# Self attention and FFN of a perceiver layer: from two batches and two FFN steps to a pipeline over four row tiles

### What does this kernel compute?

```
# self attention: 16 query heads, 8 key heads, 64 wide; rope on q and k
att = einsum('bhqd,bhkd->bhqk', q, k) / 16
att = 50 * tanh(att / 50);  masked causally;  softmax
x = x + (att @ v) @ Wo
# FFN: 512 -> 1408 -> 512
qx, sx, sc = quantise(x)            # one scale per row, fp8 steps
g = qx * sx @ Wg.T * sc;  u = qx * sx @ Wu.T * sc      # Wg, Wu: fp8 steps with a scale per row of W
t = silu(g) * u
x = x + (quantise(t) @ Wd.T, with its scales)
```

### What was edited?

The self attention and FFN of a row tile become steps of a pipeline over the four tiles, i = 0 to 3, and each engine's program is a list of such steps. Tile 0's norm moves into the cross attention of tile 3, its projections ahead of the last cross output projection. Queries are written once, rotated keys are summed on POOL and written twice, so a contraction is 64 deep; the two query heads of a key head are two products in the upper and the lower 64 rows of the PE array. A unit of scores is 4 blocks of 128 x 128 for two heads, in two banks; tiles 0 and 2 (first of a batch) have two units, tiles 1 and 3 four. v is 66 wide instead of 96. The gate is scaled by one DVE operation out of PSUM. Rounding uses ACT for the magnitude and two fused DVE operations in place of DVE, POOL, DVE. The FFN of a tile no longer waits for all of self attention.

The core of the diff (the rest renames, moves buffers and lists the same kind of steps for POOL, ACT and DVE):

```diff
+        def pe_scores(i, u):
...
+            ps = [take(("s", i, u, r)) for r in range(REP)]
+            ends = [None, None]
+            for n, (kh, kt) in enumerate(unit_blocks(i, u)):
+                for r in range(REP):
+                    h = slice(r * AD, (r + 1) * AD)
+                    ends[r] = T.matmul(ps[r].t[:, n * P:(n + 1) * P], kT[kt % 3][h, kh * P:(kh + 1) * P],
+                                       qT[i % 2][h, kh * P:(kh + 1) * P], start=True, stop=True, tile_position=(r * AD, 0))
...
+        def dve_gate_scale(i, c):
...
+            V.scalar_tensor_tensor(g[c % 2][:, 0:n], ps.t[:, 0:n], xs[:, 3:4], wsg[:, o:o + n], ALU.mult, ALU.mult).then_inc(ps.read[0], 1)
...
+        def act_t_magnitude(i):
...
+            for o, blocks in THALF:
+                e = slice(o * P, (o + blocks) * P)
+                act.inc(A.activation(t[:, e], t[:, e], ACT.Copy, scale=ts[:, 1:2]))
+                A.wait_ge(act.sem, act.n)
+                A.activation(tm[:, e], t[:, e], ACT.Abs, scale=2.0 ** 20).then_inc(s_tmag, 1)
...
+        def dve_t_round(i):
...
+                dve.inc(V.scalar_tensor_tensor(t[:, e], tm[:, e], ROUND, t[:, e], ALU.max, ALU.add))
+                V.wait_ge(dve.sem, dve.n)
+                V.scalar_tensor_tensor(tq[:, e], tm[:, e], ROUND, t[:, e], ALU.max, ALU.subtract).then_inc(s_tq, 1)
...
             for ti in range(NT):
                 pe_cross(ti)
-            pe_output_projection(NT - 1)
-            T.wait_ge(s_identb, 1)
-            for b in range(B):
-                pe_self(b)
-            for step in range(NT // TU):
-                pe_ffn(step)
+            pe_project_queries(0, 0)
+            pe_project_queries(0, 1)
+            pe_project_keys(0)
+            pe_project_values(0)
+            pe_output_projection(NT - 1)
+            pe_project_transposes(0)
+            pe_h_transpose(("shT", 1), s_hN_s, 1)
+            pe_scores(0, 0)
+            pe_scores(0, 1)
+            pe_project_queries(1, 0)
+            pe_project_queries(1, 1)
+            pe_values(0, 0)
+            pe_project_keys(1)
+            pe_values(0, 1)
+            pe_project_values(1)
+            pe_project_transposes(1)
...
+            pe_scores(2, 0)
+            pe_scores(2, 1)
+            pe_ffn_in(0)
+            pe_attention_out(1)
+            pe_values(2, 0)
+            pe_project_queries(3, 0)
+            pe_values(2, 1)
+            pe_project_queries(3, 1)
+            pe_project_keys(3)
+            pe_attention_out(2)
+            pe_project_values(3)
+            pe_project_transposes(3)
+            pe_ffn_out(0)
+            pe_scores(3, 0)
+            pe_scores(3, 1)
+            pe_ffn_in(1)
+            pe_values(3, 0)
+            pe_scores(3, 2)
+            pe_values(3, 1)
+            pe_scores(3, 3)
+            pe_ffn_out(1)
+            pe_values(3, 2)
+            pe_values(3, 3)
+            pe_ffn_in(2)
+            pe_attention_out(3)
+            pe_ffn_out(2)
+            pe_ffn_in(3)
+            pe_ffn_out(3)
...
+            act_x_magnitude(1)
+            act_attention_out(2)
...
+            dve_ffn_in(2)
+            dve_attention_out(3)
+            dve_t_top(2)
+            dve_attention_add(3)
+            dve_x_norm(3)
+            dve_t_round(2)
...
-            SP.wait_ge(*ot_at["xo", NT - 1].read)
+            SP.wait_ge(*ot_at["xo", NT - 1].done)
```

More of the change, by code:

```diff
@@ L36 @@
 ASCALE = 256.0 ** -0.5
-VW = 96
+VW = 66
 FI = 1408
@@ L201, in build @@
-        tri = m.put("tri", [P, P])
-        rden = [m.put(f"rden{i}", [P, 2 * REP]) for i in range(2)]
[L203 to L217, removed]
+        px = [m.put(f"px{i}", [P, 8 * P]) for i in range(3)]
@@ L490, in pe_ffn @@
-        def pe_ffn(step):
-            tis = [step * TU + u for u in range(TU)]
-            for u, ti in enumerate(tis):
-                ps = take(("xq", ti))
-                T.wait_ge(s_xq, ti + 1)
+            ps = take(("so", i))
+            if i == 0:
+                T.wait_ge(ld["wao"], 16)
+            for n in range(2):
+                T.wait_ge(*at["yT", i, n].read)
+            matmuls([(ps.t[:], [(yT[:, k * P:(k + 1) * P], wao[:, k * D:(k + 1) * D]) for k in range(8)])]).then_inc(ps.done[0], 1)
@@ new lines, in pe_ffn_in @@
+        def pe_ffn_in(i):
+            ps = take(("xq", i))
+            T.wait_ge(s_xq, i + 1)
+            pb = ps.t[:].bitcast(BF16)
+            for k in range(DC):
+                ins = T.transpose(pb[:, k * P:(k + 1) * P], xq[:, k * P:(k + 1) * P], identb[:])
+            ins.then_inc(ps.done[0], 1)
+            for c in range(NCH):
+                o, n = chunk(c)
+                for key, qw in (("pg", qwg), ("pu", qwu)):
+                    ps = take((key, i, c))
+                    T.wait_ge(*at["xq", i].read)
+                    if i == 0 and c == 0:
+                        T.wait_ge(ld["qwg" if key == "pg" else "qwu"], 16 * DC)
+                    matmuls([(ps.t[:, 0:n], [(xqT[:, k * P:(k + 1) * P], qw[:, k * FI + o:k * FI + o + n])
+                                             for k in range(DC)])]).then_inc(ps.done[0], 1)
@@ L498, in pe_ffn @@
                 ins.then_inc(ps.done[0], 1)
-            for i in range(NCH):
-                o, n = chunk(i)
-                for u, ti in enumerate(tis):
-                    T.wait_ge(*at["xq", ti].read)
-                    xqT = ft[u]["xqT"]
-                    for key, qw in (("pg", qwg), ("pu", qwu)):
-                        ps = take((key, ti, i))
-                        if ti == 0 and i == 0:
-                            T.wait_ge(ld["qwg" if key == "pg" else "qwu"], 16 * DC)
-                        matmuls([(ps.t[:, 0:n], [(xqT[:, k * P:(k + 1) * P], qw[:, k * FI + o:k * FI + o + n])
-                                                 for k in range(DC)])]).then_inc(ps.done[0], 1)
@@ L527, in tensor_program @@
+            if i == 0:
+                T.wait_ge(ld["qwd"], 16 * NB)
+            for n in range(2):
+                T.wait_ge(*at["tq", i, n].read)
+            matmuls([(po.t[:], [(tqT[:, k * P:(k + 1) * P], qwd[:, k * D:(k + 1) * D]) for k in range(NB)])]).then_inc(po.done[0], 1)
         def tensor_program():
@@ new lines, in act_unit @@
+        def act_unit(i, u):
+            no = unit_no(i, u)
+            x = px[no % 3]
+            if no == 0:
+                A.wait_ge(*ot_at["xo", NT - 1].done)
+            if no >= 3:
+                v, w = [(j, n) for j in range(NT) for n in range(units(j))][no - 3]
+                A.wait_ge(*at["y", v, w if v % TPB else 2 * w + 1].done)
+            for r in range(REP):
+                ps = at["s", i, u, r]
+                A.wait_ge(*ps.done)
+                A.activation(x[:, r * 512:(r + 1) * 512], ps.t[:], ACT.Tanh, scale=ASCALE / SOFTCAP).then_inc(ps.read[0], 1)
+            for r in range(REP):
+                A.wait_ge(*at["s", i, u, r].read)
+            A.activation(x[:], x[:], ACT.Exp, scale=SOFTCAP).then_inc(s_px, 1)
```

860 lines of the change are left out of this document (453 added, 407 removed).

### What did one profiled run look like?

How to read it: one execution, slowest core, us unless ns; L and a number is a source line. 1 busy time by engine, 2 the same in 40 slices (tenths; PEclk the granted TensorE clock), 3 DMA queues, 4 the chain that set the end, 5 groups by cost and what they waited for, 6 DMA issues and landing times.

```text
span 630.2 us, 6542 instructions
## 1 busy us (share of the span) xinstructions
PE 489.1 (78%) x2420; PEld 338.3 (54%) x2420; DVE 310.4 (49%) x623; ACT 180.2 (29%) x299; POOL 148.1 (23%) x146
## 2 busy tenths in 40 slices
PE   2899868696999969996969799997999965241805
PEld 1456557666967767765947355663456722110402
DVE  1344465466464657557563143121332225976594
ACT  1122341434133332433140011620016303511522
POOL 3003222123120412011200032520324203342540
PEclk9999998799899979998888799998999996756757
DMA  7783610161032311114167485000000000000000
GB/s 255 265 276 108 227 51 1 51 225 63 1 101 112 126 51 50 63 64 145 57 225 158 78 160 151 1 0 1 0 0 1 2 0 1 0 1 33 1 0 34
DMA packets 41999, 49.48 MB, mean 79 GB/s; under 512 B 24624, under 2 KB 29360, under 8 KB 41456
## 3 DMA queue, kind: packets, MB, share of 16 engines
q1 hardware_dynamic: 39232, 31.50, 17.4%
q0 software_dynamic: 2736, 17.56, 8.0%
HBM read 39.34 MB, written 5.39 MB: 71 GB/s over the span
## 4 chain that ended last, share of the span: by engine, by line
PE 60%; DVE 21%; ACT 6%; issue 6%; POOL 3%; DMA 2%; SPq 1%; DVEq 0%; ACTq 0%; POOLq 0%
PE ps L260 47%; PE psO L260 4%; DVE wst L857 2%; DVE g L886 2%; DVE wr L870 2%; DMA wo<-in_W_o 2%; PE ps L296 2%; PE ps L269 2%; DVE t L975 2%; ACT wr L603 2%; ACT wm L605 1%; DVE qr L712 1%; PE ps L432 1%; PE ps L382 1%; DVE t L965 1%
## 5 line engine op out<-in xcount | busy, mean ns | idle before, releaser
L260 PE MATMUL psO<-vo,oc 128*128 128x512 f32 x128 | 56.1, 596 | 0.9 <-DVE oc L712 0.9
L260 PEld LDWEIGHTS psO<-vo,oc 128*128 128x128 f32 x128 | 37.4, 295 | 17.2 <-issue 1.1
L517 PE MATMUL ps<-identb,tq 128*128 128x128 bf16 x44 | 4.9, 257 | 38.2 <-DVE tq L1033 38.2
L1099 POOL TENSOR_TENSOR pr<-pr,sm 128x288 f32<-128x288 f32 x16 | 17.0, 1062 | 74.5 <-DVE sm L832 74.5
L260 PE MATMUL ps<-wq,hT 128*128 128x512 f32 x64 | 33.0, 675 | 1.4 <-ACT hT L548 1.4
L260 PE MATMUL ps<-ct,wkvc 128*128 128x384 f32 x96 | 33.0, 487 | 1.1 <-DVE ct L712 1.1
L603 ACT ACTIVATE wr<-wr,wst 128x512 f32<-128x512 f32 (+1 forms) x26 | 20.5, 830 | 44.6 <-DVE wst L862 44.6
L260 PE MATMUL ps<-kc,qa 128*128 128x96 f32 x128 | 32.6, 343 | 0.0
L260 PE MATMUL ps<-msk,eg 128*128 128x96 bf16 x64 | 14.7, 229 | 21.8 <-DVE qr L712 21.8
L1064 POOL TENSOR_TENSOR st<-st,half 128x1 f32<-128x1 f32 x12 | 6.7, 555 | 103.1 <-DVE st L721 102.9
L260 PE MATMUL ps<-pt,kn 128*128 128x128 f32 x128 | 20.0, 309 | 12.9 <-ACT pt L548 12.9
(11 more groups left out here) (183 smaller groups left out, 1110.5 us busy)
## 6 DMA issues: line engine op xcount, KB each, us to landing
wo<-in_W_o SPq DMA_DIRECT2D x4, 1024.0 KB, 9.3
q_rows<-wb SPq DMA_DIRECT2D x11, 256.0 KB, 2.0
wr<-in_w_down SPq DMA_DIRECT2D x4, 704.0 KB, 4.5
wao<-in_Wo SPq DMA_DIRECT2D x1, 2048.0 KB, 9.7
wq<-in_Wq SPq DMA_DIRECT2D x1, 2048.0 KB, 9.0
q_down<-wb SPq DMA_DIRECT2D x4, 352.0 KB, 2.6
uq_lo<-in_W_uq SPq DMA_DIRECT2D x4, 256.0 KB, 4.1
uk<-in_W_uk SPq DMA_DIRECT2D x4, 256.0 KB, 4.2
```

The source lines that it names most:

```text
L260: ins = T.matmul(o, l, rh, start=n == 0, stop=n == len(terms) - 1)
L517: ins = T.transpose(pb[:, s * P:(s + 1) * P], w["tq"][i][:, s * P:(s + 1) * P], identb[:])
L1099: G.tensor_tensor(pv, pv, sm[n][:, 8:12].unsqueeze(2).to_broadcast([P, 4, GK]), ALU.mult).then_inc(s_prob, 1)
```

### How fast was the old version?

| | us |
|---|---|
| median of 3 runs (lowest, highest) | 634.16 (631.01, 635.0) |
| the profiled execution | 631.56 |
| its span, first to last instruction | 630.2 |
| busy: PE, DVE, ACT, POOL | 489.1, 310.4, 180.2, 148.1 |

### What was predicted before the run?

PE bounds the self-attention halves, a DVE, ACT and POOL chain the FFN steps. Walking the fixed engine lists gave 376.8 us at cross-attention's end, 521.0 after tile 3's scores, 619.8 span, plus 1.4: 621 us, range 611 to 632 (8 in 10: 600 to 640).

### What happened to the run time?

New time over old: 0.9742, so faster.

The change makes the kernel faster: 617.0 us (median of 4 runs, 616.04 to 617.96) against 633.63 us of the kernel before on the same chip (4 runs, 631.01 to 635.0). The ratio is 0.9742, 95% interval 0.9706 to 0.9778, so 16.6 us. The forecast was 621 us with a range of 600 to 640. The profiled execution took 617.96 us, its span is 616.6 us.

A forecast was written before the change was run, and what follows sets the result against it.

The forecast's parts named there:

- PE's wait on Wq: End of cross-attention: tile 0's projections come first, so PE waits some 6.5 us for the load of Wq, landing at 346.5.
- xo(3) done: End of cross-attention: projections 9.3 + 6.9, then tile 3's output projection 14.1, ending at 376.8 us.
- wait for yT(0), so(0) done: Tile 0's self output projection: PE waits 2.4 us for ACT, two units ahead of the yT copy; projection done at 420.0.
- wait of so(2), its start: Tile 2's self output projection: PE waits 8.5 us behind k rope, POOL sum, norm and ACT magnitudes; starts at 497.8.
- the price of a score unit: Self-attention scores on PE: 16 records of 128 columns on 64 rows, between 0.87 and 1.75 us, taken as 1.75.
- rival 1: Scores: the two halves run at once, 0.87 us less on each of 5 score groups; 617 us, chance 0.17.
- the 0.16 us that I allowed: PE drain at each of sixteen switches of tiling mode: 0.16 us each, up to 2.6 us, held by the range.
- Restarts: PE at the lower clock level after waits: three output projections priced 2.4 us more, two down projections 2.15 and 3.4.
- Rival 2: PE stays at the upper clock level over waits of 3 to 8 us, 15 us less: 606 us, chance 0.10.
- Rival 3: From 450 us on PE's lower clock level persists, at 0.67 34.5 us more, 15 counted: 641 us, chance 0.15.
- Rival 4: Waits ahead of output projections (2.4, 4.6, 8.5, 5.7 us) vanish as the pipeline fills: 598 us, chance 0.08.
- ACT's table loads: On ACT: four more table loads of 1.28 us; a further drain per switch would add some 4 us to the sum.

The follow-up runs named there:

- three moves: Against the changed kernel: tile 3's cross output projection ahead of tile 0's projections; yT(2) copied early; yT(1), yT(3) copied and t(2) rounded early. Together 585.77 us.
- PE kept busy: Changed kernel plus 24, 24 and 32 unread products on PE before its waits for the rounded t of tiles 1, 2 and 3: 616.71 us.
- the gate undone: Changed kernel, but ACT copies the gate out of PSUM and POOL scales it, with four gate buffers: 625.59 us.
- kernel with xo(3) first: Changed kernel with tile 3's cross output projection on PE ahead of tile 0's projections instead of behind them: 605.9 us.

### Why the prediction held, and which term did not

Forecast against the profile after, step by step (us; "done" is where the next record starts or the row ends):

| step | forecast | measured |
|---|---|---|
| PE's wait on Wq | 6.5 | 8.26 |
| xo(3) done | 376.8 | 378.9 |
| two score units at the upper level | 3.5 | 2.0 |
| wait for yT(0), so(0) done | 2.4, 420.0 | 3.18, 422.5 |
| ffn_in(0) starts on PE | 453.7 | 455.0 |
| yT(1) copied behind it | 466.1 | 465.8 |
| wait of so(2), its start | 8.5, 497.8 | 7.41, 496.9 |
| scores of tile 3 done | 521.0 | 517.3 |
| ffn_in(1) starts | 525.6 | 522.9 |
| so(3) starts | 569.1 | 566.0 |
| t(2) rounded on DVE, behind the norm of tile 3 | 586.1 | 583.9 |
| last ffn_in done on DVE | 604.4 | 600.3 |
| span | 619.8 | 616.6 |

**The order of waits was right.** Each wait named in the prediction is in the profile: Wq, the yT copies behind ACT's units, behind ffn_in, behind the power on POOL, and the rounding of t(2) behind the norm of tile 3. The experiments show what such waits weigh: three moves that add no work and take none away are worth another 31 us. The FFN waited for none of its weights: from 340 us on, Wq is the only load that PE waits for.

**The mis-sized term is the price of a score unit.** I took 1.75 us, the upper of my two bounds; it is 1.0 us, 0.89 for eight pairs of records and the rest at the switches around them, so the mechanism of rival 1 held. What the trace of before could not show is that the halves run at once. That the time is rival 1's 617 us as well is in part luck: that sum took 0.87 us off five score groups, each of which is two units in the sum, and a later start gave back what it left out (below). The Trainium skill's TensorEngine Tiling (Array Packing), Key Properties, has tiles load and multiply in parallel, and with records of either half 0.006 us apart the trace agrees. It also has a drain at every change of mode; here the lone unit at 424.29 us takes 0.29 us more, from the start of the last record ahead of it to the first behind it, than records 0.112 us apart would, 0.14 us for each of its two switches, near the 0.16 us that I allowed. Whether that is a drain the records do not tell.

**What offset it.** xo(3) ended 2.1 us later than forecast. The wait on Wq was 1.8 us longer, for Wq was issued at 339.36 us: 1.9 us of delay by the norm, and 2.4 us in which this profile's cross attention stood later anyway. By the scores of tile 3 the lag of 2.1 us had become a lead of 3.7, and the end kept 3.2 of it. The cheaper units took 6.3 us off that stretch: 0.5 for the first pair, which ran at the lower level in part, 1.5 for each of three pairs, 0.66 for each of two single units. Part of that went into longer waits for ACT behind them, 3.18 instead of 2.4 us for yT(0) and 3.78 instead of 2.9 us ahead of ffn_in(0).

**Restarts.** I priced output projections behind a wait at 9.4 us; they took 8.80, 8.90 and 10.18. Rival 2 (no restarts) fell: without its wait the same projection takes 7.03 to 7.11 us. Rival 3 (the lower level persists) fell with a clock of 0.81 from 450 us on, inside the 0.8 to 0.85 forecast. Rival 4 (the waits vanish) did not happen in this order.

**ffn_in.** From PE's first gate product to the last maximum I had 11.65 us at the lower level and some 11 at the upper; the four tiles took 10.2, 11.2, 9.3 and 9.3. ACT's table loads are there, four more than before, as the prediction had it, but three of the five run while ACT waits for DVE. Two rows, the load for SiLU and its first use, and an Exp behind its load (answering to the earlier trace rows):

```profile
454.89 1.28 ACT L730 ACT_TABLE_LOAD   x1
456.59 0.52 ACT L730 ACTIVATE g<-g 128x384 f32<-128x384 f32 x1 [0.41 <-DVE g L1059]
...
517.76 1.28 ACT L705 ACT_TABLE_LOAD   x1
519.05 1.06 ACT L705 ACTIVATE px<-px 128x1024 f32<-128x1024 f32 x1
```

ACT starts the Exp 0.01 us behind the load's end; the drain that the Trainium skill's ScalarE: Activation LUTs, What ACT_TABLE_LOAD costs, adds to a switch does not show here either.

**The gate** in one operation, which I did not price by itself, shortens ffn_in by 6.5 us over the four tiles and the kernel by some 3 us, which is hardly clear of the noise. The rounding through ACT was not undone by itself, so its share is not shown.

### What carries over to other kernels?

A pipeline of hand-ordered lists is worth what its order hides: look, per engine, for a short copy that another engine waits for and that stands behind long work of its own, and move the copy ahead. Such a wait on PE is worth its length and some 2 us more, because PE's next work starts at the lower level; filling the wait with idle products did not give that back here, where shorter waits followed. Price a piece that the trace has never shown by both bounds, and measure the bound that decides.

### What was not expected of the hardware?

- The load of Wq, 2 MB in one transfer, landed 8.3 to 16.1 us behind its issue in the profiles of these kernels (9.0 before, 9.5 after). Where PE waits for it, that goes into the time: PE's wait was 8.26 us in the changed kernel, 11.57 with PE kept busy and 14.88 with the gate undone. The kernel with xo(3) first hides it (13.5 us in its profile, and no wait).
- Short fp32 records start 0.11 us apart in the whole array, with 66 columns as with 96, and as far apart within one half; records of two halves start together (0.006 us apart). With one half's eight records listed ahead of the other's, PE still started three of the second half ahead of the first half's last.
- The down projection fell to the lower level (4.85 us) behind three waits of only about 1 us with 0.5 and 0.6 us of work between them, with PE's products at the upper level just before. Behind one wait of 1.52 us, with PE busy for 15 us before it, it kept the upper level (2.32 us at 513.10).
